# Spectral convolution with residual: the low rows' scratch copy laid out by step, and weights issued behind rows

## The edit

The scratch copy becomes `[8 steps, 128 rows of 16 KB and a pad of 4 KB]`, so that a step's 128 rows lie together. A step's rows are loaded in one transfer of 2.1 MB instead of eight of 262 KB. The low rows of an image are stored in eight transfers of 8 rows (every row to another step's block) instead of two of 32 rows that lay together. The two halves of the weights of rounds 2 and 3 were both issued in step n = 2r-3 before that step's store and row load; each is now issued in a step of its own, n = 2r-2 and n = 2r-1, after that step's store and row load.

```diff
--- before.py
+++ after.py
@@ -47,6 +47,7 @@
 NU = M2 // KQ
 BDN = 4
 DGE_RING = 1024
+PAD = 1024
 NXC = 4
 BDW = G4 * B
 WCH = C * 2 * M2 * RI
@@ -100,7 +101,8 @@
         def sem(name):
             return ctx.enter_context(nc.semaphore(name))
 
-        low_rows = nc.dram_tensor("low_rows", [2, B, M1, PIX], F32, kind="Internal").ap()
+        STEP = P * PIX + PAD
+        low_rows = nc.dram_tensor("low_rows", [NI, STEP], F32, kind="Internal").ap()
 
 
         const = sb("const", NCONST)
@@ -232,18 +234,23 @@
             def store(b):
                 sp.wait_ge(added, NG * (b + 1))
                 for i, (lo, hi) in enumerate(PIECES):
-                    dst = image(out, b)[lo:hi] if i == 0 else low_rows[i - 1, b]
-                    sp.dma_start(dst, X[b % XS][lo:hi]).then_inc(x_out[b % XS][i], 16)
+                    if i == 0:
+                        sp.dma_start(image(out, b)[lo:hi], X[b % XS][lo:hi]).then_inc(x_out[b % XS][i], 16)
+                    else:
+                        for g in range(G4):
+                            row = ((i - 1) * G4 + g) * B + b
+                            sp.dma_start(low_rows[:, row * PIX:(row + 1) * PIX],
+                                         X[b % XS][lo + g * NI:lo + (g + 1) * NI]).then_inc(x_out[b % XS][i], 16)
 
             def reload(b):
                 k = b % XS
                 for i, (lo, hi) in enumerate(PIECES):
-                    sp.wait_ge(x_out[k][i], 16 * (b // XS))
+                    sp.wait_ge(x_out[k][i], (16, 16 * G4, 16 * G4)[i] * (b // XS))
                     sp.dma_start(X[k][lo:hi], image(x, b)[lo:hi]).then_inc(x_in[k], 16 * (hi - lo) // M1)
 
             def stored(b):
-                for piece in x_out[b % XS]:
-                    sp.wait_ge(piece, 16 * (b // XS + 1))
+                for i, piece in enumerate(x_out[b % XS]):
+                    sp.wait_ge(piece, (16, 16 * G4, 16 * G4)[i] * (b // XS + 1))
 
             def load_weights(r, s):
                 i, run = r % 2, 2 * M2 * RI
@@ -255,10 +262,8 @@
                     sp.dma_start(dst.rearrange("p (d n) -> p d n", d=C), src).then_inc(w_in[i][s], 16)
 
             def load_rows(n):
-                for s in range(2):
-                    for g in range(G4):
-                        part = slice(s * LOW + g * B, s * LOW + (g + 1) * B)
-                        sp.dma_start(L[n % 2][part], low_rows[s, :, NI * g + n]).then_inc(l_in[n % 2], 16)
+                src = low_rows[n, 0:P * PIX].rearrange("(p x) -> p x", p=P)
+                sp.dma_start(L[n % 2], src).then_inc(l_in[n % 2], 16)
 
             def store_rows(n):
                 sp.wait_ge(cor_added, NG * (n + 1))
@@ -290,15 +295,15 @@
             load_rows(0)
             load_rows(1)
             for n in range(NI):
-                if n % 2 == 1 and n + 3 < NI:
-                    sp.wait_ge(mixed, MIXES * (n + 1))
-                    for s in range(2):
-                        load_weights((n + 3) // 2, s)
                 if n >= 1:
                     store_rows(n - 1)
                     if n + 1 < NI:
                         sp.wait_ge(l_out[(n - 1) % 2], 16 * 2 * G4 * ((n - 1) // 2 + 1))
                         load_rows(n + 1)
+                r = n // 2 + 1
+                if 2 <= r < NI // 2:
+                    sp.wait_ge(mixed, MIXES * (2 * r - 2))
+                    load_weights(r, n % 2)
             store_rows(NI - 1)
             for s in range(2):
                 sp.wait_ge(l_out[s], 16 * 2 * G4 * (NI // 2))
@@ -330,8 +335,8 @@
                     if s == 0:
                         if n == 0:
                             pool.wait_ge(tables_in, 16)
-                            for piece in x_out[(B - 3) % XS]:
-                                pool.wait_ge(piece, 16 * ((B - 3) // XS + 1))
+                            for j, piece in enumerate(x_out[(B - 3) % XS]):
+                                pool.wait_ge(piece, (16, 16 * G4, 16 * G4)[j] * ((B - 3) // XS + 1))
                         if n == 1:
                             pool.wait_ge(u_ready, NQ * B)
                             pool.wait_ge(modes_done, 2 * (B - 1))
@@ -527,7 +532,7 @@
 
             def correct(n, m):
                 if m == 0:
-                    dve.wait_ge(l_in[n % 2], 16 * 2 * G4 * (n // 2 + 1))
+                    dve.wait_ge(l_in[n % 2], 16 * (n // 2 + 1))
                 dve.wait_ge(cor_done, NG * n + m + 1)
                 rows = Lcw[n % 2][:, m * CG:(m + 1) * CG, :]
                 nc.vector.tensor_tensor(rows, bank[6 + m % 2][:, :].rearrange("p (c w) -> p c w", w=W), rows,
```

## The program it belongs to

```python
def _compl_mul2d(a, w): return jnp.einsum('bctq,dctq->bdtq', a, w)

def _L0_conv_ref(x, w1, w2):
    xc = jnp.transpose(x, (0, 3, 1, 2))             # x: (16, 128, 128, 32) f32
    scale = jnp.sqrt(H * W)
    ft = jnp.fft.rfft2(xc, axes=(-2, -1)) / scale
    ft = ft.at[:, :, :m1, :m2].set(_compl_mul2d(ft[:, :, :m1, :m2], w1c))    # m1 = m2 = 32
    ft = ft.at[:, :, -m1:, :m2].set(_compl_mul2d(ft[:, :, -m1:, :m2], w2c))
    out = jnp.fft.irfft(ft, n=W, axis=-1) * scale   # along W only: H stays in frequency
    return jnp.transpose(out, (0, 2, 3, 1))

def _gn(v):   # per image and channel, over H and W
    ...
    return ((g - m) / jnp.sqrt(s + eps)).reshape(v.shape)

x = x + _L0_conv_ref(_gn(x), L0_conv_w1, L0_conv_w2)
```

## Where the time went without the edit

| | kernel before |
|---|---|
| median of 3 runs | 622.46 us |
| the profiled execution: its own time | 621.1 us |
| its span in the trace | 619.3 us |
| granted TensorE clock, mean | 0.927 |
| TensorE matmul busy | 492.6 us (80%) |
| weight load / VectorE / ScalarE / GpSimd busy | 418.7 / 370.9 / 378.7 / 329.4 us |
| DMA: moved, mean rate | 118.72 MB, 192 GB/s |
| DMA share and rate, 0 to 340 us | 0.68, 201 GB/s |
| DMA share and rate, 400 to 450 us | 1.03, 179 GB/s |
| DMA share and rate, 500 to 550 us | 0.89, 178 GB/s |
| DMA share and rate, 550 to 600 us | 0.92, 165 GB/s |
| one GpSimd operation of the weight preparation (L343) | 1.99 us median |

### One profiled run, no edit

One profiled execution on the slowest core, in us unless ns is written; L12 is line 12 of the kernel. 1 busy time (PEld: TensorE's weight loads), 2 busy tenths in 40 slices (PEclk: granted clock), 3 DMA queues, 4 the chain that ended last, 5 costly groups with the idle time before them and its releaser, 6 DMA issues.

```text
span 619.3 us, 12380 instructions
## 1 busy us (share of the span) xinstructions
PE 492.6 (80%) x4736; PEld 418.7 (68%) x4736; DVE 370.9 (60%) x672; ACT 378.7 (61%) x994; POOL 329.4 (53%) x330
## 2 busy tenths in 40 slices
PE   0899999999999999999997887599267942985960
PEld 0778888888888888888885676477256741764740
DVE  3558876797779777977755342477064612662661
ACT  1887888788888888888875578065424540462100
POOL 2287678766976697668769956066023330600000
PEclk9999999999999999999999799699779985997886
DMA  8803696659766876686993979999989988989876
GB/s 360 349 2 103 171 268 211 187 170 253 220 183 178 238 230 186 195 207 189 221 220 98 205 202 194 167 203 214 135 204 150 222 174 203 135 204 205 115 160 135
DMA packets 43050, 118.72 MB, mean 192 GB/s; under 512 B 3952, under 2 KB 36720, under 8 KB 36848
## 3 DMA queue, kind: packets, MB, share of 16 engines
q1 hardware_dynamic: 42992, 117.93, 79.8%
HBM read 67.58 MB, written 50.33 MB: 190 GB/s over the span
## 4 chain that ended last, share of the span: by engine, by line
PE 43%; DVE 17%; DMA 15%; ACT 8%; SPq 7%; issue 4%; POOL 3%; POOLq 0%
DVE rows L463 8%; PE bank L574 8%; DMA ubuf<-low_rows 7%; PE bank L587 7%; PE bank L656 7%; ACT fbuf L414 5%; PE bank L560 4%; PE bank L605 4%; PE bank L606 4%; SPq L269 3%; PE bank L634 3%; DMA rows<-low_rows 3%; PE bank L636 3%; DVE rows L533 2%; SPq L261 2%
## 5 line engine op out<-in xcount | busy, mean ns | idle before, releaser
L450 ACT ACTIVATE bd<-spec 32x256 f32<-32x256 f32 x256 | 107.0, 418 | 117.0 <-PE bank L636 113.9
L414 ACT ACTIVATE fbuf<-bank,mb 128x128 f32<-128x128 f32 x512 | 158.5, 492 | 19.7 <-PE bank L574 17.8
L574 PEld LDWEIGHTS bank<-const,bd 128*128 128x128 f32 x1024 | 127.7, 195 | 17.7 <-issue 15.8
L574 PE MATMUL bank<-const,bd 128*128 128x128 f32 x1024 | 134.9, 278 | 2.7 <-ACT fbuf L414 2.7
L463 DVE TENSOR_TENSOR rows<-bank,rows 128x512 f32<-128x512 f32 x104 | 114.9, 1175 | 35.7 <-PE bank L560 35.7
L656 PE MATMUL bank<-const,spec 128*128 128x256 f32 x256 | 75.3, 441 | 59.8 <-DVE ubuf L533 49.2
L372 POOL TENSOR_TENSOR ubuf<-fbuf,mb 128x512 f32<-128x512 f32 x64 | 82.2, 1285 | 44.2 <-issue 40.8
L656 PEld LDWEIGHTS bank<-const,spec 128*128 128x128 f32 x256 | 52.1, 216 | 72.0 <-DVE ubuf L533 52.4
L560 PE MATMUL bank<-const,ubuf 128*128 128x128 f32 x512 | 79.8, 289 | 14.7 <-DVE rows L463 10.4
L560 PEld LDWEIGHTS bank<-const,ubuf 128*128 128x128 f32 x512 | 66.0, 195 | 27.1 <-issue 26.6
L373 POOL TENSOR_TENSOR ubuf<-fbuf,mb 128x512 f32<-128x512 f32 x64 | 82.1, 1283 | 0.0
(11 more groups left out here) (70 smaller groups left out, 763.9 us busy)
## 6 DMA issues: line engine op xcount, KB each, us to landing
out_dram<-rows SPq DMA_DIRECT2D x13, 1024.0 KB, 4.4
low_rows<-rows SPq DMA_DIRECT2D x26, 512.0 KB, 6.3
rows<-x_in_dram SPq DMA_DIRECT2D x9, 1024.0 KB
rows<-x_in_dram SPq DMA_DIRECT2D x18, 512.0 KB
rows<-x_in_dram SPq DMA_DIRECT2D x4, 2048.0 KB
rows<-w_dram SPq DMA_DIRECT2D x16, 512.0 KB, 9.1
ubuf<-low_rows SPq DMA_DIRECT2D x32, 256.0 KB, 10.7
rows<-low_rows SPq DMA_DIRECT2D x32, 256.0 KB, 12.0
```

What stands on the lines that cost most here:

```text
L414: last = nc.scalar.activation(F[:, 1:FW, ch], a_bank[g % 2][:, c * H:(c + 1) * H], ACT.Copy, scale=rstd[:, par * C + ch:par * C + ch + 1])
L450: last = nc.scalar.activation(BD[v % BDN][part, :, :, to * B:(to + 1) * B], sn[part, s, u * KQ:(u + 1) * KQ], ACT.Copy)
L574: last = nc.tensor.matmul(a_bank[g % 2][:, c * H:(c + 1) * H], XC[g % NXC][:, c, :], along_h, start=True, stop=True)
```

## Forecast, written ahead of the run

The prediction took a serial tail of stores, row loads and weights as the bound: correction 1 near 427 us, two 86 us pairs to 599, then 18, 10 and 13 to 640, less 4 for overlap: 636 us, range 604 to 656.

## Measured

New time over old: 1.055, so slower.

The changed kernel takes 656.05 us (median of 4 runs, 654.56 to 657.68) against 621.43 us before (620.20 to 624.35): the ratio is 1.055, 95% interval 1.050 to 1.060. It is 34.6 us slower.

What follows compares the result with a forecast made beforehand.

Steps and rivals of the forecast that it cites:

- weights take it back: Tail from 370 us: weights issued after a store's landing and a row load take back the row loads' gain, 5 to 9 us each.
- the sum of a pair: Tail, two steps from the end of correction 1: stores, row loads, weights, GpSimd, one step in series, 86 us against about 70.
- the slices at 126 to 132 GB/s: Tail of the kernel before: taken as the rate while weights load, giving 16 us per half of 2.1 MB at 130 GB/s.
- pieces of 8 partitions: Image stores: nine issues instead of three should mostly hide behind TensorE; named as a risk upward, without a size.
- the tail of the sum: After the two pairs, ending at 599: one more step 18 us, last corrections 10, last store 13, giving 640.
- The forecast's 427 us for the end of correction 1: Start of the sum in the tail: correction 1 ends near 427 us, some 8 us earlier than before.
- a row load in about 6 us at 360 GB/s: Tail: one 2.1 MB load over 128 partitions takes about 6 us, where two before had 15.6 and 17.1 us.
- The strongest other way: Tail: weights landing beside the stores make a pair 68 us, the end 603; faster by over 1% 0.25, within 1% 0.2.

## Afterwards

### Why the prediction was wrong: the right cause, too small a sum

**The main cause.** The kernel is slower because the weights of the last two rounds now arrive after the mixes that need them. TensorE stands still for them 42.7 us ahead of mix 4 and 43.2 us ahead of mix 6, the first mixes of those two rounds. With the layout alone and the weights left in their old place the kernel took 580.7 us, with the weights moved alone 699.9 us (one run), with both 656.1 us, with neither 620: moving the weights costs 75 to 80 us whatever the layout, and the layout gives back 39 to 44.

**What was forecast.** 636 us, within 604 to 656, slower, as the likeliest case (0.55). The direction and its mechanism were right. The measured change is +34.6 us where +13.5 was forecast (636 against 622.5), and 656.05 us lies just over the top of the range.

**Step "weights take it back": the mechanism shown, the sum of a pair right by luck.** The forecast counted 86 us from the end of correction 1 to that of correction 3, and again to that of correction 5. Measured from store to store: 433.3 to 519.8 us is 86.5, and to 607.0 is 87.2. But its terms were wrong and cancelled. A store with its landing was put at 9 us and took 13.0 (433.3 to 446.3) and 14.9 (457.2 to 472.1). The row load and a half of the weights were put at 22 us a time and took 10.8 (446.3 until SyncE was free for the next store) and 18.3 (472.1 to 490.4). Three GpSimd operations were put at 6 and took 4.9. The step after the wait was put at 18 us and took 24.5 (495.3 to 519.8), its first 3.7 us at a granted clock of 0.50. That the sum of a pair came out within 1.2 us is luck. The same pairs in the kernel before were put at about 70 us and had taken 64.3 and 66.5 from correction to correction.

**Where the weights' price came from.** The prediction read the slices at 126 to 132 GB/s as weights loading. Nearly all of them lie between the issue of a row load in eight transfers and its landing: 433 to 452 us, 457 to 477, 504 to 522 and 527 to 545. In the first of these stretches no weights had been issued since 418 us. It is the rate of row loads over 16 partitions (125 GB/s where one was alone), and the forecast took it for that of weights. In the changed kernel the stretch 481 to 490 us, with TensorE idle and weights landing behind row load 4, runs at 174 GB/s, by which 2.1 MB would take an estimated 12 us where the forecast had 16 (us; busy of the engines; PEclk; DMA share; GB/s):

```profile
481.00:490.00 9.00, 0.00 (x0) 0.00 (x0) 0.00 (x0) 0.00 (x0) 0.00 (x0) 0.50 1.01 174
495.30:499.00 3.70, 3.70 (x65) 3.58 (x66) 0.00 (x0) 0.01 (x1) 3.70 (x3) 0.50 0.02 4
499.00:519.00 20.00, 19.09 (x254) 15.72 (x256) 14.78 (x16) 13.40 (x32) 6.22 (x4) 0.96 0.01 2
```

**The failing steps: the pieces of 8 partitions, put at nothing, and the tail of the sum.** The forecast had correction 1 ending near 427 us, then 172 us for two pairs, then 18, 10 and 13 for one step, the last corrections and the last store: 640, of which it took 4 off for overlap. Measured: 433.3, then 173.7, then 20.5, 14.7 and 13.3: 655.5. So 6.3 us were lost ahead of the pairs, 1.7 in them, and 7.5 behind them, and nothing overlapped. A step was sized from two stores 18.6 us apart, which both began late because SyncE was held: their corrections had ended at 406.8 and 427.2 us, 20.4 apart. The last corrections, 10 us in the forecast without a source, took 14.7; VectorE's eight additions alone would be about 9.4 (an estimate, eight of 1.17 us), and each of them waits for TensorE.

**The 6.3 us ahead of the pairs hide a larger miss.** The forecast's 427 us for the end of correction 1 was called some 8 us earlier than before. But before it had also ended at 427.2 us, and only its store began at 436.9. In the trace with the low rows stored in two transfers it ended at 417.2 us, with the eight pieces at 433.3. So the faster first row load gave 10 us, the pieces took 16, and a start that was read some 8 us late covered half of what the pieces cost. That this term was off by 6 and not by 16 is luck too.

**The step "pieces of 8 partitions should mostly hide behind TensorE" was wrong.** With the low rows of an image stored in two transfers instead of eight the changed kernel took 642.3 us, 14 us less. That is the largest single term that the sum lacked. TensorE does hide them until about 335 us: image 14's store begins at 337.8 us, before at 338.2. Then two things meet them. GpSimd waits 5.9 us for the store of image 13 before it may prepare the first weights, and TensorE waits for GpSimd behind it (9.7 us in one wait, 4.0 before); the last image's store begins at 366.0 instead of 360.4 us. And its eight issues take 10.85 us of SyncE where two took 2.70, with the next weights and the first row load behind them: that row load is issued at 384.4 instead of 372.3 us and lands at 399.5 instead of 393.3. With two transfers and the new layout GpSimd does not wait for that store, TensorE waits 4.0 us, and the row load is issued at 371.4 and lands at 384.6.

In the stretch 339 to 348 us of the changed kernel, while the middle rows of an image and such pieces are stored, the DMA engines are busy 0.65 and move 193 GB/s; in 339 to 345 us of the kernel before, with two pieces, 1.01 and 314 GB/s (two kernels, same columns):

```profile
339.00:348.00 9.00, 0.77 (x4) 0.77 (x4) 0.00 (x0) 0.00 (x0) 9.00 (x8) 0.56 0.65 193
```
```profile
339.00:345.00 6.00, 3.33 (x15) 3.33 (x16) 0.00 (x0) 0.00 (x0) 6.00 (x6) 0.67 1.01 314
```

The Trainium skill ("DMA: Bandwidth & Descriptors", Why a DMA increments its semaphore by 16 and not by 1) says that a transfer from SyncE is split over the largest number of engines up to 16 that divides its slowest dimensions, on the lowest-numbered ones: 8 for such a piece, 16 for one of 32 rows. The trace agrees: from 341 to 345 us, after most of the middle rows had gone, the share was 0.51 at 78 GB/s, where two pieces of 32 rows had 1.01. No run here shows whether the pieces are slow for the engines that they use or for the partitions that they read.

**The step "a row load in about 6 us at 360 GB/s" was nearly right, and for the reason given.** The one-transfer load runs at 318 GB/s and lands 7.7 us after issue at the least, 9.3 in the median of eight with the layout alone, where eight transfers of 16 rows ran at 125 GB/s. The forecast took the rate from transfers over 128 partitions and that was the right row. That the rows lie together in memory has no part in it: with eight transfers from the contiguous block the rate was 127 GB/s and the kernel took 635.2 us, 54 us more than with one.

**The strongest other way** (weights land beside the stores, 603 us) did not happen with the weights behind the store. Close to it comes the kernel with each half of the weights ahead of the store and row load of its step: 607.7 us, with the waits down to 23.9 and 16.7 us and the pairs at 67.2 and 60.4 us from correction to correction, of which the forecast had said 68. With both halves in the old step, rows first all the same, the kernel took 582.9 us: so it was neither the priority of rows nor the transfer time of the weights in itself that cost the time, but that half of a round was left with less than one step between its issue and its mix, behind a store that itself waits for the correction before.

**What stays open.** Whether eight transfers are slow for their number or for the 16 partitions that each writes was not separated, and neither was why pieces of 8 partitions hold SyncE.

### What to carry to other kernels

When transfers of one queue are put in a new order, write down for each the operation that needs it next and the last thing it now waits for; if a store that waits for step n-1 stands ahead of an input of step n+1, the engines stop for the landing, the loading and the preparation in series, and no faster load beside it makes up for that (75 us lost here against 39 gained). Time the two halves of such a change apart: the layout alone made the kernel 6% faster and was hidden in a change that made it 5.5% slower. Fetch in few transfers that cover all 128 partitions (which of the two counts was not separated here), and don't buy that on one side with 8-row pieces on the other without counting their issues where the stages meet. And take the end of a step from the engine that ends it, not from the store that follows: the store may start late for another reason, by up to 23 us here.

### What the runs showed of the hardware

Transfers of 16 partitions, 262 KB each and eight in a row, ran at 125 to 127 GB/s with the DMA engines showing busy 1.02 to 1.04, whether their rows lay 512 KB apart in memory or together; one transfer of the same 2.1 MB over 128 partitions ran at 318 GB/s at a share of 0.84. A full DMA share is thus no sign of a full rate.

The Trainium skill ("SBUF — State Buffer", Door 1: The DMA port swizzle) says that the rate depends on how many of the buffer's 16 ports a transfer's partitions reach, and by its map 16 neighbouring partitions reach 4 of them. An estimate from that page, a quarter of its 435 GB/s, is 109 GB/s for one such transfer; the 125 GB/s measured, with neighbours overlapping, agrees roughly, and no run here varied the partitions alone.

In the changed kernel SyncE was held for 9.1 to 11.9 us by the eight issues of each row store, though an issue can take 0.42 us, and for 10.8 us by eight issues of 131 KB. An issue thus has no fixed price, and the length of the queue ahead does not explain it: the eight took 9.1 and 9.3 us with the DMA engines idle before them (share 0.01 from 499 to 519 us and from 601 to 607), and 3.7 us in the kernel before right behind the eight issues of a row load that took another 15 us to land. The cause stays open.

After each of the two waits for weights, 43 us long, TensorE ran its first 3.7 us at a granted clock of 0.50 (1.2 GHz), and the next 20 us at 0.96 and 0.94, as the stretches at 495 and 499 us above show for the first.
